# Layer 0's front: a compact norm per token, spread by TensorE, and a new split of work among the engines

## The diff under test

The sum of squares per token is now one column for each of the 8 tiles of 128 tokens (128x8 in all, a product with one column of ones); its root and reciprocal are taken on this compact form, and TensorE spreads it to 128x512 by a product with the identity, the reciprocals as weights that are repeated over 64 columns. VectorE copies the projections out of PSUM before it multiplies them. Squares (now from hT), the addition of the gated D and the hold of the second gate move to GpSimd, whose share of the norms goes from three tiles to four. Steps are put in a new order on every engine, the gate weights of the experts among them; the modulation weights are loaded earlier, the modulation products use three PSUM tiles, 14 products on the identity run before them, and the logits come apart from the turning back.

```diff
 GRP = 4
-ACT_TILES = 5
+ACT_TILES = 4
+IDENT_SET = 6
 AHEAD = 6
-FRONT_NORMS = ((0, 0), (0, 1), (0, 2), (0, 3), (1, 0), (1, 1), (1, 2), (1, 3))
 LN_EPS, RMS_EPS = 1e-5, 1e-6
...
 h_rows = [view(4096 + 1024 * u, W8) for u in range(2)]
-sq = view(6144, W8)
-rms, ups = ([view(7168 + 1024 * k + L * u, L) for u in range(2)] for k in range(2))
+sq = [view(6144, W8), view(16384, W8)]
+rms = [view(7168 + NC * u, NC) for u in range(2)]
+ups = [view(8192 + L * u, L) for u in range(2)]
 stats = view(9216, 6 * T)
...
+def mod_bank(l, bp):
+    return (2, 3, 1, 2)[bp] if l == 0 else bp % 2
+
 def over_tiles(ap, n=NC):
...
         sp.dma_start(ct[:, 8 * l:8 * l + 8], A[f"L{l}_cT"]).then_inc(c_in, 16)
+    sp.dma_start(wm[0], A["L0_wmod"]).then_inc(wm_in[0], 16)
     for be in range(2):
...
         sp.dma_start(a2[half], col(A["L0_attn_A"])).then_inc(dt_in, 16)
-    sp.dma_start(wm[0], A["L0_wmod"]).then_inc(wm_in[0], 16)
     load_x(1)
...
-    for k, bp in FRONT_NORMS:
+    def norm_too(k, bp):
         pool.wait_ge(fr_rates[k], bp + 1)
...
         last.then_inc(fr_normed_too[k], 1)
+
+    def squares(bp):
+        h = hT[:, bp * W8:(bp + 1) * W8]
+        pool.wait_ge(fr_hT[0], bp + 1)
+        after(pool, a0_up, bp - 1)
+        pool.tensor_tensor(sq[bp % 2], h, h, ALU.mult).then_inc(a0_sq, 1)
+
+    def add_d(bp):
+        pool.wait_ge(a0_gates, 2)
+        pool.wait_ge(fr_normed[0], bp + 1)
+        pool.wait_ge(fr_normed_too[0], bp + 1)
+        pool.tensor_tensor(tiles(x_sb, bp), tiles(x_sb, bp), over_tiles(d_gated[bp]), ALU.add).then_inc(a0_shifted, 1)
+
+    norm_too(0, 0)
+    squares(0)
+    norm_too(0, 1)
+    norm_too(0, 2)
+    squares(1)
+    norm_too(0, 3)
+    add_d(0)
+    squares(2)
+    add_d(1)
+    squares(3)
+    add_d(2)
+    norm_too(1, 0)
+    add_d(3)
+    norm_too(1, 1)
+    norm_too(1, 2)
+    norm_too(1, 3)
     finish(pool, 1)
+
+    def hold_gate(l, j):
+        g = mod[l][:, :].rearrange("p (b j c) -> p b j c", j=6, c=C)[:, :, j, :]
+        sign, size = (x.rearrange("p (b c) -> p b c", c=C) for x in (held_sign, held_size))
+        chain.link(pool.tensor_scalar(sign, g, 0.0, 2.0, ALU.is_ge, ALU.mult))
+        chain.link(pool.tensor_scalar(sign, sign, -1.0, None, ALU.add))
+        chain.link(pool.tensor_tensor(size, g, sign, ALU.mult))
+        chain.link(pool.tensor_scalar(size, size, 0.25, None, ALU.max))
+        chain.link(pool.tensor_tensor(g, size, sign, ALU.mult))
+
+    hold_gate(0, GB)
...
     pool.wait_ge(mod_out, 2 * BP + 2)
-    for j in (GA, GB):
-        g = mod[1][:, :].rearrange("p (b j c) -> p b j c", j=6, c=C)[:, :, j, :]
-        sign, size = (x.rearrange("p (b c) -> p b c", c=C) for x in (held_sign, held_size))
-        chain.link(pool.tensor_scalar(sign, g, 0.0, 2.0, ALU.is_ge, ALU.mult))
-        chain.link(pool.tensor_scalar(sign, sign, -1.0, None, ALU.add))
-        chain.link(pool.tensor_tensor(size, g, sign, ALU.mult))
-        chain.link(pool.tensor_scalar(size, size, 0.25, None, ALU.max))
-        chain.link(pool.tensor_tensor(g, size, sign, ALU.mult))
+    hold_gate(1, GA)
+    hold_gate(1, GB)
     finish(pool, 2)
...
         last.then_inc(fr_hT[0], 1)
-        after(act, a0_up, bp)
-        for be in range(2):
-            b = 2 * bp + be
-            last = act.activation(sq[:, be * L:(be + 1) * L], ps[bp % 2][:, be * L:(be + 1) * L], ACT.Square,
-                                  scale=mod_cols[0][:, b:b + 1], bias=mod_cols[0][:, B + b:B + b + 1])
-        last.then_inc(a0_sq, 1)
...
         act.wait_ge(a0_up, bp + 1)
-        after(act, a0_scaled, bp - 1)
-        act.activation(rms[bp % 2], ps[2][:, L:2 * L], ACT.Sqrt, bias=rms_eps, scale=1.0 / C).then_inc(a0_rms, 1)
+        after(act, a0_wide, bp - 1)
+        act.activation(rms[bp % 2], ps[2][:, L:L + NC], ACT.Sqrt, bias=rms_eps, scale=1.0 / C).then_inc(a0_rms, 1)
...
+    root(0, 0)
     columns_out(0)
-    root(0, 0)
     norm(0, 0)
...
     root(0, 1)
-    norm(0, 1)
     modulation_out(0, 2)
     modulation_out(0, 3)
+    act.wait_ge(gw, 33)
+    act.activation(wg_n[0:E, 0:1], wg_t[0:E, 0:1], ACT.Sqrt).then_inc(gw, 1)
+    norm(0, 1)
+    root(0, 2)
+    norm(0, 2)
     rms_root(0)
     first_hT(1)
-    act.wait_ge(gw, 33)
-    act.activation(wg_n[0:E, 0:1], wg_t[0:E, 0:1], ACT.Sqrt).then_inc(gw, 1)
-    root(0, 2)
-    norm(0, 2)
-    act.wait_ge(consts_made, 2)
-    first_hT(2)
-    spread_states(0)
-    rms_root(1)
     root(0, 3)
     norm(0, 3)
+    act.wait_ge(consts_made, 2)
+    spread_states(0)
+    first_hT(2)
+    rms_root(1)
+    spread_states(1)
     first_hT(3)
-    spread_states(1)
-    rms_root(2)
     root(1, 0)
     norm(1, 0)
+    rms_root(2)
     second_hT(0)
     spread_states(2)
-    rms_root(3)
+    rows_back(0)
     root(1, 1)
     norm(1, 1)
-    rows_back(0)
+    rms_root(3)
+    second_hT(1)
     spread_states(3)
-    second_hT(1)
+    rows_back(1)
     root(1, 2)
     norm(1, 2)
-    rows_back(1)
     second_hT(2)
+    rows_back(2)
     root(1, 3)
     norm(1, 3)
-    rows_back(2)
     second_hT(3)
...
-    def scale_up(bp):
+    def rms_inverse(bp):
         dve.wait_ge(a0_rms, bp + 1)
         dve.reciprocal(rms[bp % 2], rms[bp % 2]).then_inc(a0_rec, 1)
-        dve.wait_ge(a0_rec, bp + 1)
+
+    def take_up(bp):
+        dve.wait_ge(a0_up, bp + 1)
         after(dve, a0_scan, bp - 1)
-        dve.tensor_tensor(ups[bp % 2], ps[2][:, 0:L], rms[bp % 2], ALU.mult).then_inc(a0_scaled, 1)
+        dve.tensor_copy(ups[bp % 2], ps[2][:, 0:L]).then_inc(a0_taken, 1)
+
+    def scale_up(bp):
+        dve.wait_ge(a0_taken, bp + 1)
+        dve.wait_ge(a0_wide, bp + 1)
+        dve.tensor_tensor(ups[bp % 2], ups[bp % 2], ps[2][:, L:2 * L], ALU.mult).then_inc(a0_scaled, 1)
...
-    def add_d(bp):
-        dve.wait_ge(fr_normed[0], bp + 1)
-        dve.wait_ge(fr_normed_too[0], bp + 1)
-        dve.tensor_tensor(tiles(x_sb, bp), tiles(x_sb, bp), over_tiles(d_gated[bp]), ALU.add).then_inc(a0_shifted, 1)
-
     def add_y0(bp):
...
+    def gates_of(bp):
+        last = dve.tensor_tensor(c_gated[bp], cmat, mod_of(0, bp, GA), ALU.mult)
+        chain.link(dve.tensor_tensor(d_gated[bp], d_bc, mod_of(0, bp, GA), ALU.mult))
+
     measure(0, 0)
+    spread_c = lambda l: dve.tensor_scalar(st[l].rearrange("k (b n) -> k b n", n=CH),
+                                           cth[:, 8 * l:8 * l + 8].unsqueeze(2).to_broadcast([P, B, CH]), 0.5, None, ALU.mult
+                                           ).then_inc(cond_spread, 1)
     dve.wait_ge(cond_tanh, 1)
     chain.link(dve.scalar_tensor_tensor(cth, cth, 1.0, ct, ALU.add, ALU.mult))
-    for l in range(2):
-        dve.tensor_scalar(st[l].rearrange("k (b n) -> k b n", n=CH),
-                          cth[:, 8 * l:8 * l + 8].unsqueeze(2).to_broadcast([P, B, CH]), 0.5, None, ALU.mult
-                          ).then_inc(cond_spread, 1)
+    spread_c(0)
     dve.wait_ge(a0_exp, 1)
...
     dve.tensor_tensor(dt_terms[:, 3:4], dt_terms[:, 2:3], dts, ALU.mult).then_inc(a0_par, 1)
+    spread_c(1)
     rates(0, 0)
...
     dve.tensor_scalar(nb, bmat, normw, None, ALU.mult).then_inc(a0_gates, 1)
+    dve.wait_ge(gw, 32)
+    chain.link(dve.tensor_tensor(wg_n[0:E, :], wg_s[0:E, :], wg_s[0:E, :], ALU.mult))
+    dve.tensor_reduce(wg_t[0:E, 0:1], wg_n[0:E, :], AX_X, ALU.add).then_inc(gw, 1)
     dve.wait_ge(a0_exp, 2)
...
     chain.link(dve.tensor_scalar(cmat, cmat, dts, None, ALU.mult))
+    measure(0, 2)
     rates(0, 1)
-    dve.wait_ge(mod_out, 1 + BP)
-    hold_gate(0, GA)
-    for bp in range(BP):
-        last = dve.tensor_tensor(c_gated[bp], cmat, mod_of(0, bp, GA), ALU.mult)
-        chain.link(dve.tensor_tensor(d_gated[bp], d_bc, mod_of(0, bp, GA), ALU.mult))
-    dve.sem_inc(a0_gates, 1)
-    dve.wait_ge(gw, 32)
-    chain.link(dve.tensor_tensor(wg_n[0:E, :], wg_s[0:E, :], wg_s[0:E, :], ALU.mult))
-    dve.tensor_reduce(wg_t[0:E, 0:1], wg_n[0:E, :], AX_X, ALU.add).then_inc(gw, 1)
-    measure(0, 2)
-    rates(0, 2)
-    scale_up(0)
-    scan(0)
     dve.wait_ge(gw, 34)
...
     dve.tensor_scalar(wg_n[0:E, :], wg_s[0:E, :], wg_t[0:E, 2:3], None, ALU.mult).then_inc(gw, 1)
-    add_d(0)
+    measure(0, 3)
+    rates(0, 2)
     dve.wait_ge(gw, 36)
     dve.tensor_copy(wg_t[0:16, :], ps[3][0:16, 0:E]).then_inc(gw, 1)
-    measure(0, 3)
+    dve.wait_ge(mod_out, 1 + BP)
+    hold_gate(0, GA)
+    take_up(0)
+    rms_inverse(0)
     rates(0, 3)
+    gates_of(0)
+    gates_of(1)
+    scale_up(0)
+    scan(0)
+    gates_of(2)
+    gates_of(3)
+    dve.sem_inc(a0_gates, 1)
     dve.wait_ge(gw, 38)
     dve.tensor_copy(w_gate, ps[3][:, 512:512 + E]).then_inc(gw, 1)
+    take_up(1)
+    rms_inverse(1)
     scale_up(1)
...
     measure(1, 0)
-    add_d(1)
+    take_up(2)
     rates(1, 0)
+    rms_inverse(2)
     scale_up(2)
...
     measure(1, 1)
-    add_d(2)
+    take_up(3)
     rates(1, 1)
+    rms_inverse(3)
     scale_up(3)
...
     measure(1, 2)
-    add_d(3)
     rates(1, 2)
-    hold_gate(0, GB)
     add_y0(3)
...
     def modulation(l, bp):
```

(75 more changed lines are left out.)

## The program it belongs to

```python
mod = (_silu(L0_c) @ L0_wmod).reshape(8, 6, 1, -1)            # L0_c 8x128
sa, ca, ga, sb, cb, gb = (mod[:, i] for i in range(6))
ga = (2 * (ga >= 0) - 1) * jnp.maximum(jnp.abs(ga), 0.25)     # gb alike
h = _layernorm(x) * (1 + ca) + sa                             # x 8x512x128, f32
x = x + ga * attn(h)
h = _layernorm(x) * (1 + cb) + sb
x = x + gb * ffn(h)          # one of 8 experts per token, chosen by logits
# attn(u):
u = u * rsqrt(mean(u * u, axis=-1) + 1e-6) * norm_w
u_proj = einsum('bti,is->bst', u, Bmat)                       # Bmat 128x64
x = the scan x[t] = a * x[t-1] + dts * u_proj[t], per state
y = einsum('bts,so->bto', x, C) + D
# layer 1 (another attention, top-2 of 8 experts) follows; the change is not in it
```

## The kernel as it stood

| | |
|---|---|
| time, median of 3 runs | 843.14 us (842.73 to 844.95) |
| the profiled execution | 842.51 us, span 840.7 us |
| busy PE, DVE, ACT, POOL over the span | 717.3, 647.3, 490.6, 573.8 us |

### Profiler output for the unedited kernel

The page is one execution under the profiler, slowest core; times in us unless marked ns, Lnnn a source line. Parts: engine busy times, 40 slices in busy tenths (PEclk is TensorE's granted clock), DMA queues, the critical chain, the costliest instruction groups (busy, mean ns, idle before and its releaser), DMA issues.

```text
span 840.7 us, 34097 instructions
## 1 busy us (share of the span) xinstructions
PE 717.3 (85%) x14830; PEld 654.2 (78%) x14831; DVE 647.3 (77%) x1061; ACT 490.6 (58%) x751; POOL 573.8 (68%) x425
## 2 busy tenths in 40 slices
PE   4357777853798999999999999999999999896997
PEld 2135666843787889989899889989888988785897
DVE  3779445645897899999999999999999999957215
ACT  5465424523583666677668666757766766637520
POOL 5111037777287889988999988898788988841750
PEclk9577579985999999999999999999999999985999
DMA  7831233421024000000000000000000000053128
GB/s 165 244 79 48 63 75 99 96 59 51 8 79 133 7 7 6 7 9 8 6 7 7 13 12 4 4 16 3 4 16 4 4 4 16 17 182 89 51 72 273
DMA packets 61582, 43.01 MB, mean 51 GB/s; under 512 B 22256, under 2 KB 54272, under 8 KB 61440
## 3 DMA queue, kind: packets, MB, share of 16 engines
q1 hardware_dynamic: 58112, 34.07, 14.7%
q0 software_dynamic: 3328, 6.82, 3.4%
HBM read 26.72 MB, written 14.16 MB: 49 GB/s over the span
## 4 chain that ended last, share of the span: by engine, by line
PE 67%; DVE 9%; issue 8%; ACT 6%; POOL 4%; DMA 3%; POOLq 0%; SPq 0%; DVEq 0%
PE psum L1845 18%; PE psum L1900 7%; PE psum L1945 7%; PE psum L1878 6%; PE psum L1936 4%; PE psum L1893 4%; PE psum L1907 4%; PE psum L1915 3%; POOL arena L529 3%; ACT arena L1040 2%; PE psum L1886 2%; PE psum L2172 2%; PE psum L2161 1%; DVE arena L1098 1%; DMA arena<-h_rows,route 1%
## 5 line engine op out<-in xcount | busy, mean ns | idle before, releaser
L1845 PE MATMUL psum<-hT,w_qkv 128*128 128x128 f32 x1408 | 173.9, 281 | 2.3 <-DVE arena L1397 1.9
L1845 PEld LDWEIGHTS psum<-hT,w_qkv 128*128 128x128 f32 x1408 | 164.7, 194 | 5.3 <-DVE arena L1397 2.1
L583 POOL TENSOR_TENSOR arena<-arena,small 128x1024 f32<-128x1024 f32 x56 | 106.0, 1914 | 47.9 <-DVE small L1410 47.9
L562 POOL TENSOR_TENSOR arena<-arena 128x1024 f32<-128x1024 f32 x56 | 106.7, 1906 | 14.3 <-ACT arena L923 13.7
L548 POOL TENSOR_TENSOR arena<-arena 128x1024 f32<-128x1024 f32 x56 | 106.6, 1903 | 0.0
L1403 DVE TENSOR_REDUCE small<-arena 128x16 f32<-128x1024 f32 x60 | 73.1, 1218 | 9.1 <-ACT arena L912 6.7
L587 POOL TENSOR_TENSOR arena<-arena 128x1024 f32<-128x1024 f32 x28 | 65.8, 2351 | 15.9 <-DVE arena L1430 15.9
L1391 DVE TENSOR_REDUCE small<-psum 128x16 f32<-128x1024 f32 x60 | 72.7, 1213 | 1.9 <-PE psum L1945 1.8
L892 ACT ACTIVATE arena<-psum 128x1024 f32<-128x1024 f32 x28 | 28.7, 1025 | 73.0 <-PE psum L1845 73.0
L1397 DVE TENSOR_TENSOR arena<-psum,small 128x1024 f32<-128x1024 f32 x60 | 70.4, 1212 | 0.1
L529 POOL DMA_INDIRECT arena<-h_rows,route x40 | 40.1, 1002 | 39.4 <-DVE route L1248 27.5
(11 more groups left out here) (325 smaller groups left out, 1662.8 us busy)
## 6 DMA issues: line engine op xcount, KB each, us to landing
y_rows<-hT SPq DMA_DIRECT2D x8, 512.0 KB, 6.4
arena<-y_rows SPq DMA_DIRECT2D x8, 512.0 KB, 8.4
o_rows<-arena SPq DMA_DIRECT2D x10, 256.0 KB
x_sb<-in_L_attn_u SPq DMA_DIRECT2D x8, 256.0 KB, 5.0
arena<-in_W_inT SPq DMA_DIRECT2D x16, 128.0 KB
arena<-in_W_out SPq DMA_DIRECT2D x64, 32.0 KB
h_rows<-arena SPq DMA_DIRECT2D x4, 512.0 KB, 3.5
h_rows<-hT SPq DMA_DIRECT2D x8, 256.0 KB, 2.4
```

Of the source, the lines that this page charges most:

```text
L562: pool.tensor_tensor(x3, x3, lr[:, tile_of(t) * 32 + k * H:tile_of(t) * 32 + k * H + H].unsqueeze(2).to_broadcast([P, H, D]), ALU.mult).th ...
L583: pool.tensor_tensor(z4, z4, r3.unsqueeze(3).to_broadcast([P, 8, 2, CH]), ALU.mult).then_inc(done, 1)
L1845: mm = pe.matmul(ps[bank][:, p * P:(p + 1) * P], w_qkv[:, j * HD + p * P:j * HD + (p + 1) * P], hT[:, at:at + P], start=True, stop=True)
```

## On the chip

Change in run time: +0.74%.

The change made the kernel slower. Over 25 runs the kernel took 851.99 us in the median (845.74 to 855.96), beside 845.2 us (840.89 to 849.09) for 25 runs of the kernel before: ratio 1.0074, 95% interval 1.0055 to 1.0092. The forecast was 829 us, range 820 to 837.

The account below looks back on a forecast made before the run. Layer 0's front was held bound by an order of waits until 48.3 us, then by VectorE. Starting 15 us sooner, less 3 for longer pairs, 2 either way in the tail, it would end 13 to 14 us sooner: 829 us, range 820 to 837.

Parts of the forecast that it names:

- The early start: Start of layer 0's front: earlier gate weights and norms let states be read at about 33 us instead of 48.3.
- longer pairs: Batch pairs in layer 0's front: some 3 of the 15 us won at the start return to TensorE's longer pairs.
- it becomes the limit; I expect no steady gain, still 10 to 12 us a pair: Pairs in layer 0's front: TensorE takes some 4 us more per pair, becomes the limit; pairs stay at 10 to 12 us.
- The price of the compact form: TensorE, per pair: one-column products 2.8 us and spreading products 2.9 us, in place of 1.6 us of two wide ones.
- The tail: End of layer 0's front: 2 us more are won or lost there.
- The routing: Chain from 96.57 us to the gathers: it moves with the front, which ends about 13 to 14 us sooner.
- The rival: Layer 0's front: TensorE stays at low clock, four pairs of 14 us or more eat the early start; 847 us; slower 0.03.

## Looking back

### Why the prediction was wrong

The forecast was 829 us; the kernel took 851.99 us, 0.7% more than before. It had the front end 13 to 14 us sooner, and it ended 5.4 us later, at 101.99 instead of 96.57 us.

**The main cause** is the new order of steps: it left TensorE waiting, and its clock fell in the waits. On ScalarE and VectorE the small root and reciprocal of the compact norm came behind the second norm of an earlier pair, where the wide ones had stood ahead of it. TensorE stood 10.6 us in two waits for two reciprocals of 0.2 us, and in the tail ScalarE turned out rows ahead of the last root. Two runs show this. With the small roots ahead of the second norms and the tail in its old order, and nothing else changed, the kernel took 846.29 us, beside 853.33 us for the changed kernel and 845.43 us for the kernel before on the same chip. With the roots alone moved, the second addition of states to x came 10.3 us behind the first, as before the change, instead of 15.3.

The clock made the waits dearer. In the longer wait the granted clock fell from 1.00 to 0.50, and the spreading behind it took 2.88 instead of 1.58 us. With nothing added but products on the identity in these waits, the clock held at 0.98 in the longer wait and at 1.00 in the 21 us behind it, the front ended at 94.95 us and the kernel took 844.64 us, ratio 0.9967 to the kernel before. With the orders mended and the waits filled, the front ended at 92.11 us and the kernel took 838.31 us, 8.0 us less than with the orders alone. It took both: the first two distances between the additions to x were 14.0 and 12.0 us with the waits filled, 10.3 and 15.3 us with the orders mended (clock 0.67 in the second), and 10.3 and 10.8 us with both, near the 10.5 and 10.2 us before the change. Either remedy by itself about makes up for the loss in the whole time, so their shares of it cannot be told apart. Not every low clock is new: the last reading of states (3.78 us) and the last two groups of logits (3.58 us each) were as slow before the change.

**The early start was right in kind and too large.** The forecast let states be read at 33 us instead of 48.3; they were read at 38.4. The gate weights no longer blocked it, and 9.9 of the 15 us came. The forecast had nothing for the projection and sums of squares of pair 0 at the low clock (5.5 us, 23.4 to 28.9 us) or for GpSimd's squares stretching a 128x8 VectorE instruction to 1.5 us. The second is not what held the reading: with the squares back on ScalarE it began at 38.9 us. What made up the 5 us stays open in part.

**The sum took the upper end of its own terms.** 15 us less 3 for longer pairs, with 2 us either way in the tail, is 10 to 14 us; the forecast used 13 to 14.

**The step that failed is "it becomes the limit; I expect no steady gain, still 10 to 12 us a pair".** The forecast added up TensorE's work and took the busiest engine for the limit of a pair. The additions to x came 15.3, 14.4 and 8.4 us apart, where they had been 10.5, 10.2 and 8.4, so two pairs took back the 8.1 us of start that were left at the first addition, and 0.8 us more, where the forecast had 3 us for this. TensorE was busy 18.1 of the 29.6 us from the first addition to the third; it was no limit by its work but by what it waited for. When its added work was taken away (the wide sums, root and 3.35 us reciprocal put back) the front still ended at 100.45 us and the kernel took 855.77 us. The price of the compact form was a little below the forecast (9.8 us of one-column products and 10.2 of spreading in four pairs, against 11.2 and 11.6), and it was not what decided.

**The tail was counted as 2 us won or lost; it lost 4.7.** From the last addition of states to the logits it took 18.7 us instead of 14.0, because ScalarE turned out rows ahead of the last root, and those rows waited for 3.58 us of logits on TensorE. With the old order of the tail put back it took 16.5 us and the front ended at 96.49. The rest comes with the logits: two of their four groups ran ahead of the last addition before, none does now, and one group stands between the last turning and the last turning back. The forecast had read the new lists of steps for what comes sooner, and not for what now stands ahead of the last norm.

**The routing was said to move with the front; it also grew by 1.4 us.** The hold of a gate on GpSimd ran beside it; one 128x8 VectorE instruction took 1.22 us instead of 0.17 and a cast 0.58 instead of 0.29. With the hold back on VectorE both were short again and the distance to the first gather was 19.37 us, as before (19.35).

**The rival came nearest, and for half of the reason.** The forecast named it: TensorE at its low clock, 14 us or more a pair, four of them, 847 us; it got a chance of 3%. Two pairs did take 15.3 and 14.4 us, and the clock was 0.65 to 0.73 there. But with the waits filled and the clock at 1.00 they still took 14.0 and 12.0 us: the order, which the rival did not have, made them long as well, and the third distance was 8.4 us as before. Whoever adds a round trip through three engines to each pair should follow it step by step through each engine's list.

Not settled is why the stages behind the logits take 744 to 754 us in traces with the same code there. The small-root order and the tail order, 3.7 and 5.5 us sooner in the front when tried singly, gave medians of 852.59 and 849.98 us, ratios of 1.0078 and 1.0075 to the kernel before, no better than the changed kernel's 1.0074. Only together, beside the changed kernel on one chip, did 7.0 us show. Of these, 3.9 us were in the front in the traces.

### What to carry to other kernels

A busy engine that is relieved uncovers the chain of waits under it. Follow each small result (a root, a reciprocal, a column of sums) through the lists of all engines it passes, and put a short step that releases TensorE ahead of a long one whose result is needed later. Where TensorE must wait anyway, see whether its clock holds in the rows behind the wait: here 46 products that compute nothing were worth 7 us of front and a ratio of 0.9967 instead of 1.0074. A first try at moving elementwise work to GpSimd should look at the short VectorE instructions beside it, and a gain of a few microseconds should be timed beside the changed kernel on the same chip.

### What the runs showed of the hardware

- **VectorE stands while GpSimd works on a two-input instruction.** A 128x8 TENSOR_TENSOR with both inputs in SBUF, 0.17 us otherwise, took 1.87 us (48.27 to 50.14) beside GpSimd's 128x1024 squares (48.21 to 50.12) and 2.19 us (50.26 to 52.45) beside its 128x1024 addition (50.08 to 52.43): each ends with the other's end, however small it is. With squares and addition off GpSimd these were 0.17 us. GpSimd's addition took 2.35 us, the squares 1.90. The Trainium skill, page "SBUF — State Buffer", section "SBUF: two separate sides", says that VectorE with two SBUF inputs and GpSimd share a port pair as an exclusive lock, held for the whole instruction; these traces agree.
- **TensorE's clock fell in a wait of 6.6 us and stayed low behind it.** Ahead of the wait the granted clock was 1.00 (45 to 50 us), in the first 5 us of work behind it 0.50. The Trainium skill, page "TensorE: Matmul & The Clock Gate", section "HAM oscillation — how this bites in real kernels", says that waits between bursts of products can put the engine back to half rate each time; here the waits filled with products show the same from the other side, with 1.00 instead of 0.66 over the 21 us behind.
- **Being busy did not bring the high clock back in the tail.** From 80 to 95 us TensorE was busy 14.5 of 15 us, with products of 8 columns and short turnings, at a granted clock of 0.50. The logits took 3.58 us a pair there and 1.95 us where the clock was high. With the orders mended and the waits filled the clock was 1.00 from 60 to 75 us and fell to 0.50 by 80 to 85 us, while TensorE was busy 17.0 of the 17 us from 75 to 92 us. The kernel before has 0.50 in its tail too (83 to 96 us, busy 9.85 of 13).
